# Down and Wc products on whole fp32 operands in a two-stream Flamingo block

### Which function is being tuned?

```python
# x: 16 x 128 x 256, ctx_512: 16 x 128 x 64, all fp32
x = x + tanh(g_xattn[0]) * L0_xattn(layernorm(x), ctx)   # 16 heads in 4 groups, then @ Wc.T + bc
x = x + tanh(g_ffn[0])   * L0_ffn(layernorm(x))
x = x + tanh(g_xattn[1]) * L1_xattn(layernorm(x), ctx)   # 32 heads in 8 groups, no projection
x = x + tanh(g_ffn[1])   * L1_ffn(layernorm(x))          # 8 experts of 176, top 2, and a shared one

def L0_ffn(x):                       # w_gate, w_up: 256 x 1024, w_down: 1024 x 256
    h = silu(x @ w_gate) * (x @ w_up)
    h = keep_the_2_largest_of_each_4(h)
    return h @ w_down

def L0_xattn(q, k, v):               # Wc: 256 x 256
    ...
    return out @ Wc.T + bc
```

### Which lines change?

The Wc and down products of the first layer take fp32 operands as they are: Wc and the down weights are loaded into tiles of their own, nothing of them is rounded or split, their activations are copied out of the accumulator once as fp32, and `whole_products` issues one matmul for each pair of tiles. The low parts `wc_lo`, `down_lo` and those of the two activations are gone, with their steps on ScalarE, VectorE and GpSimd and their semaphores. The fp32 activations lie in planes 4 to 6 of the stream's `pt` tile. GpSimd starts the w13 load after the low part of the up weights and the arrival of the down weights. The merge strings of all four engines are new; ScalarE's table loads are left to the compiler, as before. Places where only a semaphore count moves are left out of the diff.

```diff
--- before.py
+++ after.py
@@ -24,19 +24,19 @@
     "PE": (
-        "001001000110000011101011011001010100110011111010001001110110010000000100101110001110001101011101"
-        "111110110010111001110000101011001011000100101100111101001011"
+        "000000000110001110110110111010101001001111110000111100100000000000100011001010011110111011111101"
+        "100110000101100110011001111010101000001010111111001111"
     ),
     "Pool": (
-        "vc01vuvkuuukkkv0ukvu1vlklk01kk1001"
+        "01kkvkkvuvvvkukku0uckl1v0lk10101"
     ),
     "DVE": (
-        "00010111001k0100001011111w0000000001101011110100101000001001011010111111101110000010011111000011"
-        "0000111111110000000r11101111011abaabbab1100011a0ba0ba1a0a1b0bb011000101101010101101"
+        "000110010k0100010011111110000000101001110101100100000001001111111111111r000000011111000010001011"
+        "1111110000000001101011a110aa0a110babaab0aab11001b1b01b0010bb1101011101101101"
     ),
     "Act": (
-        "00i1kwg1u01u0u00000u01110111u10u1000101101100110010101100000100100111101111101010101110010100011"
-        "00101001010101101101"
+        "1k00ig0u1u000100001u110111u101000101110101101000010010001000010111111101100010000010111110101010"
+        "10011001110111011"
     ),
@@ -82,10 +82,8 @@
         up_lo = sb("up_lo", [P, KT, 2 * I0], F32R)
-        down_hi = sb("down_hi", [P, I0 // P, D], F32R)
-        down_lo = sb("down_lo", [P, I0 // P, D], F32R)
-        wc_hi = sb("wc_hi", [P, KT, D], F32R)
-        wc_lo = sb("wc_lo", [P, KT, D], F32R)
+        down_f = sb("down_f", [P, I0 // P, D])
+        wc_f = sb("wc_f", [P, KT, D])
@@ -149,14 +147,14 @@
         up_raw = [staged[k][:, 0:2 * I0] for k in range(KT)]
-        down_raw = [staged[half][:, 2 * I0:3 * I0].rearrange("p (k n) -> p k n", n=D) for half in range(2)]
+        ht_f = [pt[b][:, 4:6, :].rearrange("p g (k t) -> p (g k) t", t=P) for b in range(B)]
+        at_f = [pt[b][:, 6, 0:D].rearrange("p (k t) -> p k t", k=KT) for b in range(B)]
         ot = [pt[b][:, 0, :] for b in range(B)]
         k_raw = hid[1][0:KEY_ROWS, 0:2 * B * T].rearrange("p (t n) -> p t n", t=2)
-        wc_raw = hid[0][:, 0:KT * D].rearrange("p (k n) -> p k n", k=KT)
         cross, sums = ([pt[b][:, g, :].bitcast(BF16).rearrange("p (c a e n) -> p c a e n", c=2, a=2, e=2) for b in range(B)]
@@ -168,7 +166,7 @@
             c_ones c_round c_split c_k0 c_k1 c_vzero c_v0 c_v1 c_half c_tie c_hidzero c_w2zero
-            c_tg c_gate_hi c_gate_lo c_wc_hi c_wc_lo c_up_hi c_up_lo c_down_hi c_down_lo""".split()
+            c_tg c_gate_hi c_gate_lo c_up_hi c_up_lo""".split()
         S = {n: ctx.enter_context(nc.semaphore(n)) for n in once_names}
@@ -236,14 +234,14 @@
             sp.dma_start(par[:, :], params).then_inc(S["ld_par"], 16)
-            sp.dma_start(wc_raw, wc_t.rearrange("(k p) n -> p k n", p=P)).then_inc(S["ld_wc"], 16)
+            sp.dma_start(wc_f[:, :, :], wc_t.rearrange("(k p) n -> p k n", p=P)).then_inc(S["ld_wc"], 16)
             for part in range(2):
                 rows = w_down[CH * half:CH * (half + 1), :]
-                sp.dma_start(down_raw[half], rows.rearrange("(k p) n -> p k n", p=P)).then_inc(S[f"ld_down{half}"], 16)
+                sp.dma_start(down_f[:, CHT * half:CHT * (half + 1), :], rows.rearrange("(k p) n -> p k n", p=P)).then_inc(S[f"ld_down{half}"], 16)
             for b in range(B):
@@ -283,7 +281,7 @@
                 pool.wait_ge(S["c_up_lo"], 4)
-                pool.wait_ge(S["c_down_lo"], 2)
+                pool.wait_ge(S["ld_down1"], 16)
                 pool.dma_start(w13_r[:, :, 0:2 * I1], w13.rearrange("(k p) n -> p k n", p=P)).then_inc(S["ld_w13"], 16)
@@ -326,13 +324,6 @@
                         yield
-                for part in range(2):
-                    r = slice(CHT * part, CHT * (part + 1))
-                    pool.wait_ge(S["c_down_hi"], part + 1)
-                    pool.tensor_tensor(down_lo[:, r, :], down_raw[part], down_hi[:, r, :].bitcast(F32), ALU.subtract)\
-                       .then_inc(S["c_down_lo"], 1)
-                    yield
-
             def root(b, n):
@@ -381,11 +372,6 @@
                 act.activation(gate_hi, gate_raw, ACT.Copy).then_inc(S["c_gate_hi"], 1)
-                yield
-
-            def round_wc():
-                act.wait_ge(S["ld_wc"], 16)
-                act.activation(wc_hi[:, :, :], wc_raw, ACT.Copy).then_inc(S["c_wc_hi"], 1)
                 yield
@@ -396,11 +382,7 @@
                         yield
-                for part in range(2):
-                    act.wait_ge(S[f"ld_down{part}"], 16)
-                    r = slice(CHT * part, CHT * (part + 1))
-                    act.activation(down_hi[:, r, :], down_raw[part], ACT.Copy).then_inc(S["c_down_hi"], 1)
-                    yield
+
             def hi_of_x(b, n):
@@ -454,7 +436,7 @@
                 act.wait_ge(q["on_t"], 1)
-                act.activation(at_hi[b][:, :, :], bk[2][:, 0:D].rearrange("p (k t) -> p k t", k=KT), ACT.Copy)\
+                act.activation(at_f[b], bk[2][:, 0:D].rearrange("p (k t) -> p k t", k=KT), ACT.Copy)\
                    .then_inc(q["at_hi"], 1)
@@ -470,7 +452,9 @@
                     yield
-                    hi_of_hidden(b, c, bk[1 + c], CHT)
+                    act.wait_ge(q["h_ps"], c + 1)
+                    act.activation(ht_f[b][:, slots(c, CHT), :], bk[1 + c][:, :].rearrange("p (k t) -> p k t", t=P),
+                                   ACT.Copy).then_inc(q["h_hi"], 1)
                 yield
...
@@ -532,6 +516,12 @@
                         pe.matmul(o, a, w_lo[k], start=False, stop=False)
+
+            def whole_products(o, a, w, first, last):
+
+                for k in range(len(a)):
+                    done = pe.matmul(o, a[k], w[k], start=first and k == 0, stop=last and k == len(a) - 1)
+                return done
...
@@ -698,13 +688,9 @@
-                pe.wait_ge(S["c_wc_hi"], 1)
-                pe.wait_ge(S["c_wc_lo"], 1)
+                pe.wait_ge(S["ld_wc"], 16)
                 pe.wait_ge(q["at_hi"], 1)
-                hi_products(bk[3][:, 0:D], tiles_of(at_hi[b]), tiles_of(wc_hi), tiles_of(wc_lo), True)
-                yield
-                pe.wait_ge(q["at_lo"], 1)
-                lo_products(bk[3][:, 0:D], tiles_of(at_lo[b]), tiles_of(wc_hi), True).then_inc(q["proj"], 1)
+                whole_products(bk[3][:, 0:D], tiles_of(at_f[b]), tiles_of(wc_f), True, True).then_inc(q["proj"], 1)
@@ -721,7 +707,7 @@
                             yield
-                            pe.wait_ge(q["at_lo"], 2)
+                            pe.wait_ge(q["at_lo"], 1)
                         lo_products(o, tiles_of(at_lo[b]), tiles_of(up_hi, cols=w), True).then_inc(q[name], 1)
@@ -729,14 +715,10 @@
                     yield
-                    pe.wait_ge(S["c_down_hi"], c + 1)
-                    pe.wait_ge(S["c_down_lo"], c + 1)
+                    pe.wait_ge(S[f"ld_down{c}"], 16)
                     r = range(CHT * c, CHT * (c + 1))
                     pe.wait_ge(q["h_hi"], c + 1)
-                    hi_products(bk[3][:, 0:D], tiles_of(ht_hi[b], r), tiles_of(down_hi, r), tiles_of(down_lo, r), c == 0)
-                    yield
-                    pe.wait_ge(q["h_lo"], c + 1)
-                    last = lo_products(bk[3][:, 0:D], tiles_of(ht_lo[b], r), tiles_of(down_hi, r), c == 1)
+                    last = whole_products(bk[3][:, 0:D], tiles_of(ht_f[b], r), tiles_of(down_f, r), c == 0, c == 1)
                 last.then_inc(q["down"], 1)
...
@@ -804,12 +786,6 @@
                                       masks[0][0:KEY_ROWS, g % 2:g % 2 + 1], None, ALU.mult).then_inc(S["c_k0"], 1)
-                yield
-
-            def split_wc():
-                dve.wait_ge(S["c_wc_hi"], 1)
-                dve.tensor_tensor(wc_lo[:, :, :], wc_raw, wc_hi[:, :, :].bitcast(F32), ALU.subtract)\
-                   .then_inc(S["c_wc_lo"], 1)
                 yield
...
@@ -1009,8 +985,6 @@
                 yield
-                lo_of_x(b, 0, bk[2])
-                yield
                 dve.wait_ge(q["proj"], 1)
@@ -1019,18 +993,14 @@
                 yield
-                lo_of_x(b, 1, bk[0])
+                lo_of_x(b, 0, bk[0])
                 yield
-                lo_of_hidden(b, 0, bk[1], CHT)
-                yield
                 drop(b, 1)
-                yield
-                lo_of_hidden(b, 1, bk[2], CHT)
                 yield
...
```

More of the change, by code:

```diff
@@ L520, in stream @@
                 yield
-            merge("Act", stream, {"k": round_keys, "g": gates, "i": round_identity, "w": round_wc, "u": round_weights})
+            merge("Act", stream, {"k": round_keys, "g": gates, "i": round_identity, "u": round_weights})
         @block.tensor
@@ L669, in turn_lot @@
                 if n in (1, 4):
-                    pe.wait_ge(q["h_lo"], 3 if n == 1 else 4)
+                    pe.wait_ge(q["h_lo"], 1 if n == 1 else 2)
                 if n in (2, 3):
@@ L687, in down_1 @@
                 yield
```

(10 more changed lines are left out.)

### What does the profiler show before the change?

How to read it: one execution, slowest core, us unless ns; L and a number is a source line. 1 busy time by engine, 2 the same in 40 slices (tenths; PEclk the granted TensorE clock), 3 DMA queues, 4 the chain that set the end, 5 groups by cost and what they waited for, 6 DMA issues and landing times.

```text
span 118.7 us, 1966 instructions; the slowest of 8 cores (116.7 to 118.7 us)
## 1 busy us (share of the span) xinstructions
PE 88.8 (75%) x474; PEld 67.1 (57%) x474; DVE 75.0 (63%) x196; ACT 60.7 (51%) x119; POOL 36.2 (30%) x50
## 2 busy tenths in 40 slices
PE   0005592997779979489766999998655999997990
PEld 0004592625358658289753666433243999985990
DVE  1376769495541898997887966240575168768462
ACT  0058391946967434432241496398522497378520
POOL 5050749269379437800107000000003064000000
PEclk9999999999999999977999555799995589999999
DMA  1999990000000000899930000000000000000002
GB/s 38 196 254 179 357 344 31 0 0 0 3 6 0 0 3 0 337 444 388 406 72 0 0 0 0 0 0 6 0 0 0 0 3 3 0 6 0 0 0 88
DMA packets 4778, 9.39 MB, mean 79 GB/s; under 512 B 272, under 2 KB 3904, under 8 KB 4512
## 3 DMA queue, kind: packets, MB, share of 16 engines
q0 software_dynamic: 1888, 4.87, 13.7%
q1 hardware_dynamic: 2624, 4.14, 12.8%
q10 hardware_dynamic: 256, 0.27, 0.7%
HBM read 6.58 MB, written 0.26 MB: 58 GB/s over the span
## 4 chain that ended last, share of the span: by engine, by line
PE 55%; DVE 13%; issue 12%; ACT 8%; DMA 7%; SPq 1%; DVEq 1%; POOL 0%; ACTq 0%; POOLq 0%
PE bank L532 10%; PE bank L538 9%; PE bank L546 8%; PE bank L600 7%; DMA staged<-in_w_up 7%; PE bank L622 6%; PE bank L611 6%; PE bank L566 3%; ACT pt L441 2%; PE bank L587 2%; PE bank L534 2%; DVE mx L866 2%; DVE stat L825 1%; DVE hid L917 1%; DVE xr L899 1%
## 5 line engine op out<-in xcount | busy, mean ns | idle before, releaser
L866 DVE TENSOR_REDUCE mx<-bank 128x4 fp32r<-128x512 f32 x24 | 15.5, 684 | 8.5 <-PE bank L600 8.5
L342 POOL TENSOR_TENSOR rs<-ve,neg_half 128x1 f32<-128x1 f32 x8 | 4.5, 571 | 45.7 <-DVE ve L836 45.7
L600 PE MATMUL bank<-k,qt 96*128 96x256 f32 (+1 forms) x32 | 12.4, 495 | 4.0 <-ACT qt L420 2.9
L441 ACT ACTIVATE pt<-bank 128x512 f32<-128x512 f32 x24 | 12.6, 607 | 3.0 <-PE bank L611 3.0
L566 PE MATMUL bank<-ident_r,ht_lo 128*96 128x128 f32 x32 | 5.3, 335 | 9.9 <-ACT ident_r L377 9.3
L326 POOL TENSOR_TENSOR up_lo<-staged,up_hi 128x1024 fp32r<-128x1024 f32 x4 | 9.6, 2406 | 9.3 <-ACT up_hi L397 9.3
L600 PEld LDWEIGHTS bank<-k,qt 96*128 96x128 f32 x32 | 7.9, 291 | 6.0 <-issue 5.5
L611 PE MATMUL bank<-qt,k 100*128 100x512 f32 (+1 forms) x24 | 10.7, 521 | 0.4 <-ACT pt L441 0.4
L566 PEld LDWEIGHTS bank<-ident_r,ht_lo 128*96 128x96 f32 x32 | 4.9, 248 | 10.5 <-issue 10.5
L449 ACT ACTIVATE ht_hi<-bank 128x384 fp32r<-128x384 f32 (+2 forms) x14 | 6.7, 491 | 8.2 <-PE bank L546 8.2
L546 PE MATMUL bank<-cst,hid 128*128 128x128 f32 x42 | 7.2, 290 | 3.4 <-DVE hid L961 2.7
(11 more groups left out here) (129 smaller groups left out, 207.1 us busy)
## 6 DMA issues: line engine op xcount, KB each, us to landing
w_r<-in_w POOLq DMA_DIRECT2D x1, 3168.0 KB, 11.5
staged<-in_w_up SPq DMA_DIRECT2D x4, 512.0 KB, 10.7
w_r<-in_w POOLq DMA_DIRECT2D x1, 1536.0 KB, 12.4
staged<-in_w_down SPq DMA_DIRECT2D x2, 512.0 KB, 12.1
x<-in_x SPq DMA_DIRECT2D x2, 128.0 KB, 3.5
hid<-in_wc_t SPq DMA_DIRECT2D x1, 256.0 KB, 5.7
out<-x SPq DMA_DIRECT2D x2, 128.0 KB, 1.7
par<-in_params SPq DMA_DIRECT2D x1, 206.0 KB, 5.4
```

Of the source, the lines that this page charges most:

```text
L441: act.activation(pt[b][:, g, :], score_bank(b, SLOT_OF[L][SCORES, g])[:, :], ACT.Exp, scale=float(HD[L]) ** -0.5).then_inc(q["exp"], 1)
L600: last = pe.matmul(score_bank(b, slot)[:, ng * T * i:ng * T * (i + 1)], qt[b][0:MAX_ROW, t, P * j:P * (j + 1)], k[0:MAX_ROW, ng * t:ng * ( ...
L866: dve.tensor_reduce(mx[b][:, t, own * part:own * (part + 1), 0:ng], s, AX.X, ALU.max, negate=True)\
```

### What were the times without the change?

| | before |
|---|---|
| time, median of 3 (lowest to highest) | 121.59 us (120.93 to 121.93) |
| time of the profiled execution | 120.28 us |
| span of its slowest core (all: 116.7 to 118.7) | 118.7 us |
| PE busy | 88.8 us, 75% |
| PEld busy (weight loads, overlap PE) | 67.1 us, 57% |
| DVE busy | 75.0 us, 63% |
| ACT busy | 60.7 us, 51% |
| POOL busy | 36.2 us, 30% |
| chain that ended last | PE 55%, DVE 13%, issue 12%, ACT 8%, DMA 7% |
| granted TensorE clock of the cores | 0.913 to 0.928 |

### What happened to the run time?

Run time went down by 1.1%.

The changed kernel takes 120.36 us, the median of 20 runs (118.76 to 122.11); the kernel before took 120.91 us in its 20 runs beside them (119.95 to 122.21). The medians are 0.55 us or 0.5% apart. The ratio is 0.9892, with a 95% interval of 0.9863 to 0.9921: 1.1% or 1.3 us faster. It leaves out slow runs, among them nine of the changed kernel's 20, all over 1.5% above its fastest, and as its times scatter more than those of before, 1.1% may flatter it.

A forecast was written before the change was run, and what follows sets the result against it. The prediction took VectorE and TensorE in turn to bound the kernel around the change. 121.6 - 1.3 - 2.0 - 0.4 + 1.7 = 119.6 us, range 117.2 to 122.2 us.

The forecast's parts named there:

- 1.3 us for the low part of Wc: Before the next row maximum: VectorE's 2.58 us operation was read as the 1.30 us hole; 1.3 us taken off.
- A whole product of 256 columns: Down and Wc products: each fp32 one 0.43 to 0.53 us in place of 0.355; 20 products add 1.7 us.
- The dropped low parts of the activations and the roundings: Hidden tiles' low parts on VectorE, 2.0 us off; Wc product's wait and ScalarE's and GpSimd's roundings, 0.4 us off.
- The way to the other side: Down products at half clock: 16 cost 3.4 us more, orders regain 1.3 us, 123.7 us; over 1% slower: 0.16.
- the fall that the forecast started from: From 48 to 58.5 us, hidden tiles and down products: a granted clock of 0.84.
- the load of the later expert weights: The w13 load, issued earlier: claimed to change nothing that the end waits for; no time counted.

### Why was the forecast near, and where it was wrong?

The kernel was forecast at 119.6 us, 1.6% faster. It took 120.36 us against 120.91 us, 0.5% less by these medians and 1.1% by the ratio. Direction and range held, partly by luck: a gain that was not there stood in the sum, the gain of the merge orders did not, and a loss by collisions that was not in it either took most of that gain back.

**The main cause.** The changed kernel takes 120.36 us, where 113.86 us are possible with one wait more, because on about half of the cores VectorE is held (its operation cannot go on) beside GpSimd in the first 20 us, and the slowest of eight cores counts. In the profile four cores took 112.3 to 114.8 us, about 6 us less than a core before (medians 112.5 and 118.45 us). On the other four, VectorE's operation that writes `xq` (the normalized input of stream 1) took 4.41 us in place of 0.57 us beside GpSimd's layer-1 key tiles, its copy of values and `up_lo`, the low part of the up weights. The first up product of two such cores started at 36.7 and 31.8 us. Over 20 runs 95 of 160 core spans were above 115 us, and the slowest core was in no run under 117.2 us. With GpSimd's key tiles made to wait until VectorE had added the bias of stream 1, nothing else changed, all cores came to 111.0 to 112.3 us and the kernel to 113.86 us. So about 6 us of what the change makes possible was lost to these collisions.

**Wrong: 1.3 us for the low part of Wc.** The forecast took a hole of 1.30 us ahead of a row maximum, with no releaser named, for the 2.58 us of that operation. The operation ran at 25.0 us, and VectorE then stood 0.59 us for TensorE, so it cost the chain nothing. The hole was at 18.0 us, and in it stood a bias addition of 2.54 us that takes 0.48 us by itself. With one wait that kept GpSimd's `up_lo` from it, the kernel before fell to 119.23 us with the low part of Wc still made. A long operation in a list by line had been laid on a hole in the chain without a look at the time at which it ran.

**Missing: the merge orders.** The sum had no term for the new strings. The fp32 products alone, under the old strings, took 121.09 us, ratio 1.0004 (0.9974 to 1.0033): all of the measured gain is the orders'. With waits on GpSimd that keep it from VectorE's operations in the first 20 us, the orders were worth 4.5 us (118.22 to 113.86 us, by the ratios 0.9763 and 0.9383); without the wait they brought the collision of `xq`. Of the 3.4 us by which the mean core gained, 0.7 us lie before the first up product, 1.1 us in the up and down products and 1.6 us in the rest. The slowest core gained more: under the old strings it was the one whose up weights arrived last, since ScalarE rounds them ahead of queries that the scores need (ScalarE's rounding at 12.96 us, first up product at 34.15 us), and under the new ones, with the wait, the first up product came at 30.5 to 31.6 us on all cores.

**About right: the products.** A whole product of 256 columns was estimated at 0.43 to 0.53 us and took 0.43 to 0.44 us, 0.08 us more than three rounded ones, 1.6 us for the twenty; the forecast had 1.7 us. The dropped low parts of the activations and the roundings were put at 2.4 us, which no run measured by themselves. The difference, 0.7 us of gain, compares with 0.6 us in the stretch of the up and down products at equal clock (26.98 us before and 26.39 us with fp32 products under the old strings), and with 0.9 us between two kernels under the old strings in which such waits stood, 119.23 us with rounded products and 118.22 us with fp32 ones. The 0.9 us is loose, as the intervals of the two ratios overlap a little. Without the waits no gain showed in the time: without ScalarE's rounding of Wc the first `up_lo` came earlier and held VectorE's key tiles, 3.24 us in place of 1.14 us, on four cores of eight.

**The way to the other side did not come.** The forecast feared the down products at half clock. They ran at a granted clock of 1.00 on all eight cores, in the changed kernel and with fp32 products under the old strings. Before, the stretch had 0.94 on five cores, at 27.94 to 28.08 us, and 1.00 on three, at 26.98 to 27.23 us, so the fall that the forecast started from was not every core's. It is not the products alone that lift it: the kernel before with its one wait had 1.00 there on six cores. The mean clock of the cores, 0.913 to 0.928 before, was 0.941 to 0.971 in the changed kernel, and that is the new orders': with the fp32 products under the old orders it stayed at 0.914 to 0.929. In the rest of the kernel, from layer 1 on, the clock went from 0.85 to 0.94 and the stretch from 56.28 us on the slowest core before to 54.65 us on one of the held cores after; how much of the 1.6 us is the clock's and how much the order's was not taken apart.

**A small one.** The forecast took the load of the later expert weights to come earlier. In the changed kernel part of it moves after the down products (33 GB/s there, 6 before); no DMA stands in the chains of cores 1, 2 and 5 after 30 us, so it cost nothing seen.

### What carries over to other kernels?

A VectorE operation far above the mean of its kind is to be looked up in the timeline beside GpSimd, before it is costed: 2.54 us for 0.48, 4.41 for 0.41 or 3.24 for 1.14 us are waits, and taking other work away can move them onto a worse place. A long operation costs only what waits for it. Where eight cores run the same program, look at each core's span: two groups with equal clocks point to a race that some cores lose, and here the slowest of eight was on the lost side in all 20 runs. GpSimd work that can wait is worth a wait that lets VectorE's critical operations pass; look then at what stands behind it in GpSimd's order, as on four cores here TensorE came to wait for a copy behind the held work. One core's stretches are not the kernel's: take all eight before putting a size on a stage.

### What did the runs show of the hardware?

- VectorE can be held over several GpSimd instructions. `xq` (one fp32 input and a fp32 output in SBUF) took 4.41 us beside two key tiles, a copy and `up_lo`, which followed each other without a gap, and ended 0.16 us after `up_lo`, at 17.13 against 16.97 us; kept from them by a wait on GpSimd, it took 0.41 us. The Trainium skill ("SBUF — State Buffer", section "SBUF: two separate sides") says that VectorE and GpSimd share a port pair as an exclusive lock: between a VectorE instruction in a two-port mode, or with two SBUF inputs against a GpSimd instruction that reads SBUF, and a GpSimd instruction, the one that starts first holds it for the whole instruction, and the other fully blocks. The traces agree that VectorE stands beside GpSimd, and the runs with the waits show the price; that it is this port no run here shows. Two measurements differ from the rule. The wait went on past the ends of three GpSimd instructions, and on four cores `xq` took 0.57 us beside a key tile that had started 0.13 us ahead of it.
- The same operation at the same distance (0.12 to 0.14 us) behind the same key tiles took 0.57 us on four cores and 4.41 us on four. On the four with 0.57 us ScalarE's first rounding of the up weights, started at 11.81 to 12.20 us when they arrived, ran beside it; on the four with 4.41 us it was over (started at 9.96 to 10.97 us). Whether that or something unseen tips it was not tried.
- The loss goes both ways: beside VectorE's two-input operations GpSimd's `up_lo` took 2.95 to 2.97 us on four cores of the kernel before and 2.36 us on the others. Spans of GpSimd are rough in this profile, so the readings above rest on VectorE's.
